# Twelve tile buffers on chip, and the first two stores issued by ScalarE on its own queue

## The diff under test

There are 12 buffers, and load 11 waits only until VectorE has taken tile 1's second row tap, since tile 1's normalised image lies where tile 11 and the space behind it go. ScalarE issues stores 0 and 1 from its own list, SyncE the 12 loads and the other ten stores. To make room, the buffers of normalised images overlap more tightly in `work`, tile 1's row sums go to PSUM, tiles 2 and 5 are normalised in three parts of which two fit at a time, and the diagonals of TensorE are made for one tile at a time. A second path (`run_off_plan`), not taken with these inputs, is adapted too and left out below.

```diff
-SLOTS = 11
+SCRATCH = 256
+SLOTS = 12
...
-        tiles = sb("tiles", [P, SLOTS, HW])
+        tiles_room = sb("tiles", [P, LAST_SLOT + WIDE_SIZE])
...
         def slot(t):
-            return t if t < SLOTS else slot(STORE_ORDER[t - SLOTS])
+            return t
...
         def normed_flat(t):
-            at = sum(NORMED[:BUFFER[t]])
-            return work[:, at:at + 1 + (H - SHIFT[t][0]) * PITCH[t]]
+            if t == 1:
+                return tiles_room[:, LAST_SLOT:LAST_SLOT + normed_size(t)]
+            return work[:, NORMED_AT[t]:NORMED_AT[t] + normed_size(t)]
...
         def rowblur(t):
-            if t in TENSOR_ROWS:
+            if t in TENSOR_ROWS or t == 1:
                 return rowblur_ps[:].rearrange("p n y x -> p (n y) x")
...
         @block.sync
             def load(t):
-                if t >= SLOTS:
-                    sp.wait_ge(stored[STORE_ORDER[t - SLOTS]], 16)
+                if t == TILES - 1:
+                    sp.wait_ge(last_slot_free, 1)
...
-            for t in range(SLOTS):
-                load(t)
-            for t in STORE_ORDER[:2]:
-                store(t)
-            for t in range(SLOTS, TILES):
+            for t in range(TILES):
                 load(t)
             for t in STORE_ORDER[2:]:
                 store(t)
...
         @block.tensor, row_taps(t, part)
-                pe.wait_ge(diagonals_done, 2 * len(TENSOR_ROWS))
-                wait_normed(pe, t)
-                if n:
-                    wait_blurred(pe, TENSOR_ROWS[n - 1])
+                pe.wait_ge(diagonals_done, 2 * (n + 1))
+                wait_normed(pe, t, part)
+                wait_blurred(pe, TENSOR_ROWS[n - 1] if n else 1)
...
                 row_taps(2, 0)
                 row_taps(2, 1)
+                row_taps(2, 2)
...
         @block.scalar
+            def normalise(t, part=0):
+                n = rank(t)
+                if part == 0:
+                    shift_of(t)
+                    act.wait_ge(edge_done, n + 1)
+                elif part == 2:
+                    wait_rows(act, t, 0)
...
+            def store(t):
+                wait_blurred(act, t)
+                act.dma_start(out[t], tiles[:, slot(t), :]).then_inc(stored[t], 16)
...
                 normalise(1)
                 mean_pass(6)
+                store(0)
                 square_pass(6)
                 root(2)
-                normalise(2)
+                normalise(2, 0)
+                normalise(2, 1)
                 root(4)
                 normalise(4)
                 mean_pass(7)
+                store(1)
                 square_pass(7)
+                normalise(2, 2)
                 mean_pass(8)
                 square_pass(8)
                 root(5)
                 mean_pass(10)
-                normalise(5)
+                normalise(5, 0)
+                normalise(5, 1)
...
                 normalise(8)
+                normalise(5, 2)
...
         @block.vector
+            def free_last_slot(t):
+                wait_rows(dve, t)
+                dve.sem_inc(last_slot_free, 1)
...
                 zero_edge(1)
-                make_diagonals()
-                blur(0, {2: [(zero_edge, 2)]})
+                zero_edge(2)
+                make_diagonals(2)
+                blur(0, {2: [(zero_edge, 4)]})
...
-                blur(1, {0: [(spread, 2)], 2: [(zero_edge, 4), (finish, 2)], 3: [(spread, 3)]})
+                blur(1, {0: [(spread, 2)], 1: [(free_last_slot, 1)], 2: [(finish, 2)], 3: [(spread, 3)]})
...
-                blur(2, {2: [(finish, 5), (zero_edge, 5), (zero_edge, 3), (zero_edge, 7)], 3: [(spread, 4)],
-                         4: [(finish, 3)]})
+                blur(2, {2: [(finish, 5), (zero_edge, 5), (zero_edge, 3), (zero_edge, 7), (make_diagonals, 5)],
+                         3: [(spread, 4)], 4: [(finish, 3)]})
...
-                   dynamic_dma_scratch_size=1024)
+                   dynamic_dma_scratch_size=SCRATCH)
```

More of the change, by code:

```diff
@@ L50 @@
 NORM_ORDER = [0, 1, 2, 4, 5, 3, 7, 8, 9, 10, 6, 11]
-BUFFER = {0: 0, 1: 1, 2: 0, 4: 1, 5: 0, 3: 2, 7: 1, 8: 2, 9: 1, 10: 2, 6: 0, 11: 1}
+NORMALISE_ORDER = [(0, 0), (1, 0), (2, 0), (2, 1), (4, 0), (2, 2), (5, 0), (5, 1), (3, 0), (7, 0), (8, 0), (5, 2),
+                   (9, 0), (10, 0), (6, 0), (11, 0)]
+BEFORE = {4: 0, 5: 2, 3: 4, 7: 4, 8: 3, 9: 5, 10: 5, 6: 5, 11: 8}
+THIRDS = 3
 STORE_ORDER = [0, 1, 4, 2, 3, 7, 8, 5, 9, 10, 6, 11]
@@ L111 @@
 assert NORM_ORDER == [t for r in range(len(ROUNDS)) for t in round_tiles(r)[1]] == EARLY_TILES + LAST_TILES
-assert NORM_ORDER[:TILES - SLOTS] == STORE_ORDER[:TILES - SLOTS]
+assert set(STORE_ORDER[:2]) == {0, 1} <= set(EARLY_TILES)
 def norm_shift_blur(nc, x, tables, plan_row, identity, out):
@@ L123, in norm_shift_blur, with normed_size, behind @@
     PITCH = [W - c + 1 for _, c in SHIFT]
-    NORMED = [1 + max((H - SHIFT[t][0]) * PITCH[t] for t in range(TILES) if BUFFER[t] == n)
-              for n in range(1 + max(BUFFER.values()))]
-    BLURRED = max((H - SHIFT[t][0]) * PITCH[t] for t in VECTOR_ROWS)
+    def normed_size(t):
+        rows = H - SHIFT[t][0]
+        return 1 + (2 * rows // THIRDS if t in TENSOR_ROWS else rows) * PITCH[t]
+    def behind(t):
+        return NORMED_AT[t] + normed_size(t) - 1
+    LAST_SLOT = (TILES - 1) * HW
+    NORMED_AT = {t: 0 for t in (0, 4, 3, 8, 11)}
+    NORMED_AT[7] = behind(3)
+    BLURRED_AT = max(normed_size(t) for t in (0, 4))
+    C_AT = BLURRED_AT + max(normed_size(t) - 1 for t in VECTOR_ROWS if t != 1)
+    NORMED_AT.update({t: C_AT for t in TENSOR_ROWS + [9]})
+    NORMED_AT[10] = behind(9)
+    NORMED_AT[6] = behind(10)
+    assert behind(7) < BLURRED_AT
     WIDE = W + 1
-    WORK = max(sum(NORMED) + BLURRED, 2 * (1 + H * WIDE))
+    WIDE_SIZE = 1 + H * WIDE
+    MOVES_AT = WIDE_SIZE
+    WORK = C_AT + max(normed_size(2), behind(6) + 1 - C_AT)
     BANK = 512
@@ L134, in norm_shift_blur @@
     MOVES_READY = 3 + 5 * BITS + 1
+    assert MOVES_AT + BITS * 3 * PAIRS <= WORK
     ctx = ExitStack()
@@ L167, in norm_shift_blur @@
         bit = sb("bit", [P, PAIRS])
-        spare = sb("spare", [P, max((1 + 2 * len(TENSOR_ROWS)) * P, BITS * 3 * PAIRS)])
+        diagonal = sb("diagonal", [P, 3, P])
         unread = sb("unread", [P, HW], f8)
@@ L196, in norm_shift_blur @@
         tensor_rows = sem("tensor_rows")
+        last_slot_free = sem("last_slot_free")
         col_taps = sem("col_taps")
@@ L199, in norm_shift_blur @@
         moved = sem("moved")
-        moves = spare[:, 0:BITS * 3 * PAIRS].rearrange("p (i m n) -> p i m n", i=BITS, m=3)
-        diagonal = spare[:, 0:(1 + 2 * len(TENSOR_ROWS)) * P].rearrange("p (n q) -> p n q", q=P)
+        wide_cleared = sem("wide_cleared")
+        tiles = tiles_room[:, 0:TILES * HW].rearrange("p (n e) -> p n e", e=HW)
+        moves = work[:, MOVES_AT:MOVES_AT + BITS * 3 * PAIRS].rearrange("p (i m n) -> p i m n", i=BITS, m=3)
         row = work[0:1, 0:6 * PAIRS].rearrange("p (k n) -> p k n", k=3)
@@ L230, in normed_flat, with wide_flat, wide @@
         def normed_flat(t):
-            at = sum(NORMED[:BUFFER[t]])
-            return work[:, at:at + 1 + (H - SHIFT[t][0]) * PITCH[t]]
+            if t == 1:
+                return tiles_room[:, LAST_SLOT:LAST_SLOT + normed_size(t)]
+            return work[:, NORMED_AT[t]:NORMED_AT[t] + normed_size(t)]
         def by_rows(flat, start, t):
-            return flat[:, start:start + (H - SHIFT[t][0]) * PITCH[t]].rearrange("p (y x) -> p y x", x=PITCH[t])
+            return flat[:, start:start + normed_size(t) - 1].rearrange("p (y x) -> p y x", x=PITCH[t])
         def rowblur(t):
-            if t in TENSOR_ROWS:
+            if t in TENSOR_ROWS or t == 1:
                 return rowblur_ps[:].rearrange("p n y x -> p (n y) x")
[L242 to L247, removed]
+            return by_rows(work, BLURRED_AT, t)
+        def wide_flat(t, a):
+            room, at = (work, 0) if a == 0 else (tiles_room, 0 if t in LAST_TILES else LAST_SLOT)
+            return room[:, at:at + WIDE_SIZE]
+        def wide(t, a, start=1):
+            return wide_flat(t, a)[:, start:start + H * WIDE].rearrange("p (y x) -> p y x", x=WIDE)
         def seen(t):
@@ L261, in parts, with normed_parts, wait_normed, wait_rows @@
             return 2 if t in TENSOR_ROWS else 1
+        def normed_parts(t):
+            return THIRDS if t in TENSOR_ROWS else 1
         def wait_blurred(engine, t):
             engine.wait_ge(blurred[t], parts(t))
-        def wait_normed(engine, t):
-            engine.wait_ge(normed_done, rank(t) + 1)
-        def wait_rows(engine, t, part=-1):
+        def wait_normed(engine, t, part=-1):
+            engine.wait_ge(normed_done, NORMALISE_ORDER.index((t, part % normed_parts(t))) + 1)
+        def wait_rows(engine, t, third=-1):
             if t in TENSOR_ROWS:
-                engine.wait_ge(tensor_rows, parts(t) * TENSOR_ROWS.index(t) + part % parts(t) + 1)
```

(141 more changed lines are left out.)

## What the kernel has to compute

```python
def conv(inp, offset):                      # depthwise: each channel by itself
    off_round = jnp.round(offset)           # one (x, y) shift for 8 channels, multiples of 16 here
    out = _displace(inp, off_round)         # shift the 64x64 image, zeros come in
    frac = offset - off_round               # the rest goes into a 3x3 Gaussian
    dx, dy = field_x + frac_x, field_y + frac_y
    kern = jnp.exp(-(dx * dx + dy * dy) / (2.0 * 0.5 ** 2))
    kern = kern / jnp.sum(kern)
    return conv_general_dilated(out, kern, padding=1, feature_group_count=384)

def _gn(v, G=32, eps=1e-5):                 # group norm: 12 channels x 64 x 64, no affine
    ...
    return ((g - m) / jnp.sqrt(s + eps)).reshape(v.shape)

# x: (32, 384, 64, 64) f32, offset: (48, 2)
return x + conv(_gn(x), offset)
```

## Where the time went without the edit

| | before |
|---|---|
| median of three runs | 157.33 us |
| the profiled execution | 157.63 us, its span 155.8 us |
| spans of the 8 cores | 152.7 to 155.8 us |
| DMA moved | 25.27 MB read, 25.17 MB written, 324 GB/s over the span |
| share of the 16 DMA engines | 95.1% (queue q1) |
| VectorE busy | 118.8 us (76%) |
| ScalarE busy | 79.1 us (51%) |
| TensorE busy | 49.0 us (31%) |

### One profiled run, no edit

One profiled execution on the slowest core, in us unless ns is written; L12 is line 12 of the kernel. 1 busy time (PEld: TensorE's weight loads), 2 busy tenths in 40 slices (PEclk: granted clock), 3 DMA queues, 4 the chain that ended last, 5 costly groups with the idle time before them and its releaser, 6 DMA issues.

```text
span 155.8 us, 1007 instructions; the slowest of 8 cores (152.7 to 155.8 us)
## 1 busy us (share of the span) xinstructions
PE 49.0 (31%) x296; PEld 31.2 (20%) x296; DVE 118.8 (76%) x202; ACT 79.1 (51%) x68; POOL 0.2 (0%) x4
## 2 busy tenths in 40 slices
PE   0000000310031401499999336999404100000000
PEld 0000000210031401454443325555204100000000
DVE  2007899996999669999999999999997699980000
ACT  3001300008999999959999999679403343000000
POOL 0000000000000000000000000000000000000000
PEclk9999999999999999999999955699955555555555
DMA  4999999999999999999999989999999999999971
GB/s 114 261 270 338 338 337 337 360 341 320 349 366 324 353 337 349 349 341 400 391 257 223 328 278 435 362 353 351 353 349 374 345 341 349 345 337 339 358 271 55
DMA packets 3755, 50.54 MB, mean 324 GB/s; under 512 B 545, under 2 KB 674, under 8 KB 674
## 3 DMA queue, kind: packets, MB, share of 16 engines
q1 hardware_dynamic: 3456, 50.33, 95.1%
q10 hardware_dynamic: 290, 0.10, 0.3%
HBM read 25.27 MB, written 25.17 MB: 324 GB/s over the span
## 4 chain that ended last, share of the span: by engine, by line
DVE 67%; issue 11%; DMA 7%; ACT 4%; DVEq 0%; ACTq 0%
DVE tiles L671 18%; DVE pieces L573 14%; DVE tiles L667 12%; DVE work L652 8%; DMA work<-plan_row 7%; DVE work L646 7%; ACT work L444 3%; DVE mask L558 1%; DVE mean_var L580 1%; ACT shift L431 1%; DVE apart L603 1%; DVE scale L612 1%; DVE apart L600 1%; DVE var_i L605 0%; DVE nmean_g L598 0%
## 5 line engine op out<-in xcount | busy, mean ns | idle before, releaser
L418 ACT ACTIVATE unread<-tiles,nmean_i 128x4096 fp8e4<-128x4096 f32 x7 | 26.0, 3708 | 0.2
L671 DVE SCALAR_TENSOR_TENSOR tiles<-work,ratio,tiles 128x1568 f32<-128x1568 f32 (+13 forms) x20 | 25.1, 1254 | 0.5
L411 ACT ACTIVATE unread<-tiles 128x4096 fp8e4<-128x4096 f32 x7 | 25.2, 3606 | 0.2
L573 DVE BATCH_NORM_STATS2 pieces<-tiles 128x6 f32<-128x512 f32 x40 | 24.4, 677 | 0.0
L312 PE MATMUL nmean_ps<-nmean_i,mask 128*64 128x1 f32 x112 | 8.4, 222 | 48.7 <-DVE m_i L585 31.7
L312 PEld LDWEIGHTS nmean_ps<-nmean_i,mask 128*64 128x64 f32 x112 | 8.0, 180 | 49.5 <-DVE m_i L585 31.7
L444 ACT ACTIVATE work<-tiles,shift,scale 128x1536 f32<-128x1536 f32 (+7 forms) x12 | 17.5, 1456 | 0.4
L646 DVE SCALAR_TENSOR_TENSOR work<-work,ratio 128x1568 f32<-128x1568 f32 (+6 forms) x10 | 12.8, 1280 | 6.3 <-ACT work L444 5.9
L312 PE MATMUL var_ps<-var_i,mask 128*64 128x1 f32 x112 | 8.6, 244 | 27.3 <-DVE var_i L605 20.6
L424 ACT ACTIVATE std<-var_ps,tapsum_eps,tapsum 128x1 f32<-128x1 f32 x12 | 4.1, 341 | 23.9 <-PE var_ps L312 23.8
L312 PEld LDWEIGHTS var_ps<-var_i,mask 128*64 128x64 f32 x112 | 7.7, 210 | 28.8 <-DVE var_i L605 21.1
(11 more groups left out here) (40 smaller groups left out, 28.2 us busy)
## 6 DMA issues: line engine op xcount, KB each, us to landing
tiles<-x SPq DMA_DIRECT2D x12, 2048.0 KB, 36.6
out<-tiles SPq DMA_DIRECT2D x12, 2048.0 KB, 15.3
spare<-identity ACTq DMA_DIRECT2D x1, 64.0 KB, 17.6
table<-tables ACTq DMA_DIRECT2D x1, 36.0 KB
work<-plan_row ACTq DMA_DIRECT2D x1, 0.6 KB
```

What stands on the lines that cost most here:

```text
L411: nc.scalar.activation(unread[:], tiles[:, slot(t), :], ACT.Identity, scale=-1.0 / HW, accum_out=nmean_i[:, t:t + 1], saturate=False).then ...
L418: nc.scalar.activation(unread[:], tiles[:, slot(t), :], ACT.Square, bias=nmean_i[:, t:t + 1], accum_out=m2_i[:, t:t + 1], saturate=False). ...
L573: nc.vector.bn_stats(pieces[:, i, :], pieces_of(t)[:, i, :]).then_inc(pieces_done, 1)
L671: ins = nc.vector.scalar_tensor_tensor(y, b, ratio[:, (tap + 1) // 2, 2 * t + 1:2 * t + 2], y, ALU.mult, ALU.add)
```

## On the chip

The kernel now needs 3.1% more time.

The changed kernel takes 162.15 us (median of four runs, 162.07 to 163.11) against 157.25 us before: ratio 1.0307, 95% interval 1.0257 to 1.0358, 4.9 us slower. The profiled execution took 163.11 us, its slowest core a span of 161.3 us; all eight cores are slower (158.8 to 161.3 us against 152.7 to 155.8).

The account below looks back on a forecast made before the run. The DMA engines were taken to bound the kernel, only just. 157.3 + 2.3 for the late load + 0.3 for the rest - 1.1 for the hole and the wait's lost part gave 158.8 us, range 156.6 to 160.3.

Parts of the forecast that it names:

- VectorE would wait 2 us or a little more: Before tile 9's statistics at 68.70 us: VectorE waits for the late load 9, entered in the sum as + 2.3 us.
- ten tiles through at 65.2 us: Loads from 60 us on: 19.1 MB moved by then, at 365 GB/s ten tiles (21.0 MB) are through at 65.2 us.
- ScalarE reaches it after mean_pass(6), at about 56 to 59 us: ScalarE's list: store 0 is reached at about 56 to 59 us, while loads 8 to 10 are still moving.
- If the queues share the engines, load 9 ends when eleven tiles have moved: Load 9 beside store 0: it ends after eleven tiles (23.1 MB), at 71.0 us, not after ten, at 65.2.
- From tile 2's store on, VectorE releases the stores hardly sooner than the queue wants them: Stores from tile 2's on: DMA engines bind only just, their share falling to 0.89 before VectorE's last tap at 94.58 us.
- no gap behind to take it up: VectorE after tile 9's statistics: it works in order, with no idle time to absorb the wait of 2 us or more.
- for the hole and for what of the wait doesn't reach the end: End of the kernel: - 1.1 us for the removed hole of load 11 and the part of VectorE's wait not reaching the end.
- the forecast's price of nearly one for one: End of the kernel: a microsecond of VectorE before 94 us is nearly a microsecond at the end.
- The hole of load 11 buys little: Load 11's wait for store 0: bytes sent earlier only empty the queue sooner; the hole was put at 1 us.
- + 0.3 for the rest: ScalarE's two DMA issues and four more normalise pieces, about 1.2 us by 90 us, partly beside the wait: + 0.3 us.

## Review

### Why the prediction missed: the right wait, a quarter of its size, at twice its price

The change is 4.9 us slower (162.15 against 157.25 us) because ScalarE's stores of tiles 0 and 1 share the DMA engines with load 9 and make VectorE stand 9.6 us for it at 68 us. With the stores issued 21 and 6 us later and all else of the change kept, the wait was gone and the kernel took 154.95 us; with nothing but the two stores moved to ScalarE in the kernel before, VectorE waited 9.2 us and it took 161.95 us. The forecast was 158.8 us, range 156.6 to 160.3. The direction held, and so did the wait for load 9. Its size was a quarter of the measured one and its price at the end about double, so two errors partly cancelled: that the miss is only 3.4 us is luck.

- **"VectorE would wait 2 us or a little more": the term that was mis-sized, 2.3 us where 9.6 were measured.** The error of 7.3 us has four parts. First, 2.7 us: the arrival of load 9 was worked out from bytes moved (ten tiles through at 65.2 us), but a load counts when its last piece has landed, and that was 67.9 us in the kernel before. The trace of before has this number (issued at 6.8 us, 61.1 us to landing), and the forecast didn't look it up. Second, 1.7 us: store 0 was counted as 5.8 us (2.10 MB at 365 GB/s). With store 1 kept out of the way until 74.6 us, store 0 alone made load 9 7.5 us late (75.4 against 67.9 us); 2.4 MB more had moved by its landing, and from 60 us on the rate was 326 GB/s. Third, 2.6 us: only store 0 was counted. Store 1 goes out at 68.85 us, its packets begin at 73.8, and with it load 9 lands at 78.0 us. Fourth, 0.3 us: VectorE was at that point at 68.4 us, not 68.7. 2.3 + 2.7 + 1.7 + 2.6 + 0.3 is 9.6.
- **"ScalarE reaches it after mean_pass(6), at about 56 to 59 us": it goes out at 53.4 us**, and store 1, behind a mean pass that starts at 70.3 us, at 68.85. A DMA issue in ScalarE's list doesn't wait for the pass written ahead of it. For store 0 the forecast's sum stays as it is, since all of it is ahead of load 9's end either way. For store 1 the place matters: where the list put it behind the square pass, which has a semaphore wait on the mean pass, it went out at 74.6 us.
- **"If the queues share the engines, load 9 ends when eleven tiles have moved": the sharing is shown, the count was short.** When load 9 landed in the changed kernel 25.1 MB had moved, and not the 23.1 MB of eleven tiles; in the kernel before it was 21.7 MB and not the 21.0 of ten. The Trainium skill, "DMA: Bandwidth & Descriptors", section "Queues, rings and completion order", says that each DMA engine takes turns between its queues, a packet at a time. The trace agrees: from 60 to 65 us ScalarE's queue moved 0.95 MB and SyncE's 0.72, from 73.8 to 78 us 0.85 and 0.77 MB. Its section "Rules for kernel authors" says that spreading DMAs over several issuing engines brings no bandwidth; here it brought none (334 and 331 GB/s in the two halves of 60 to 70 us with both queues at work, 344 and 344 with one), and it took away the order.
- **"From tile 2's store on, VectorE releases the stores hardly sooner than the queue wants them", and "no gap behind to take it up": wrong for the kernel before.** A DMA share of 0.89 was read as a drained queue. It wasn't: at 94.6 us, when tile 2's store went out, tile 4's was still moving and landed at 100.9 us, and tile 2's took 12.8 us to land. The windows say the same: from 95 us on 20.0 MB still moved, nine and a half tiles where the forecast counted nine. At tile 5's store the landing took 12.2 us, where the changed kernel took 7.2: some 5 us stood in the queue. With 8.6 us of extra VectorE work in the kernel before, the time rose by 4.8 only. So the forecast's last term, - 1.1 us "for the hole and for what of the wait doesn't reach the end", would have had to be about - 5. This error worked against the first: a true 9.6 us at the forecast's price of nearly one for one would have given some 166 us.
- **"The hole of load 11 buys little" (1 us in the forecast): 2.5 us were gained without it, but by what isn't isolated.** The hole is the stretch from 80 to 85 us in the kernel before, where 184 GB/s moved while load 11 waited for the buffer of tile 0; filling it to 350 GB/s would be worth 0.8 MB or 2.4 us (an estimate). With both stores late the hole is gone and the kernel took 154.95 us against 157.41, 2.5 us less, though its last store went out 1.5 us later. That the hole alone accounts for it isn't shown: no run filled it with all else kept, and with the two stores early it was gone as well without a gain.
- **"+ 0.3 for the rest" (extra pieces of normalise, diagonals) was too small.** With the wait gone the last store went out 1.5 us later than before, 1.2 us of it after 69 us; waits of VectorE of 0.5 us for ScalarE and 0.2 us for TensorE in tile 2 are part of it.

So the change has two parts that depend on each other. Issuing the stores beside the loads costs 7.2 us in the new kernel (162.15 against 154.95 us) and 4.5 us in the old one (161.95 against 157.41 us). The rest of the change, twelve buffers above all, gains nothing on top of the early stores (162.15 against 161.95 us); together with stores issued late by ScalarE it is 2.5 us faster than the kernel before.

### What to carry to other kernels

A store issued from a second queue isn't "beside" the loads but between them: each load still out lands later by the bytes that go with it, and the first load with a margin smaller than that stops the engine that wants it. Read the margin from the landing of that load, not from an average of bytes. To know what a late engine costs at the end, compare how long a store takes to land in the busy stretch (12.2 us here) with how long it takes when hardly anything is queued ahead (7.2 us): the difference is the backlog that hides the delay. Without that backlog the cover is gone too: in the changed kernel a wait of 6.5 us cost 5.4, in the old one 8.6 us cost 4.8.

### What the runs showed of the hardware

- ScalarE's DMA issues went out ahead of the queued pass before them: at 53.36 us for a place behind a mean pass that began at 55.24, at 68.85 us for one that began at 70.31. Behind the square pass, which waits on a semaphore, store 1 went out at 74.56 us, as that pass began (74.55 us). To hold a DMA behind a pass it needs such a wait.
- A load's landing trails the bytes: by the windows ten tiles' bytes were through at about 65.5 us (320 GB/s up to there), and the tenth load landed at 67.9, when 21.7 MB had moved instead of 21.0.
- Two queues with work shared the DMA engines about evenly (0.95 and 0.72 MB in 5 us, 0.85 and 0.77 MB in 4.2 us), without more bandwidth. The packets of a store on ScalarE's queue began 3 to 5 us after its issue (53.4 and 57.7 us, 68.85 and 73.8 us in the changed kernel).
- A 2.10 MB store took 7.1 to 7.4 us from issue to landing where the store ahead of it landed about 1 us after its issue (tile 5's, five kernels), 8.1 to 8.9 us where the queue had been empty for some 2 to 4 us (tile 2's, issued at 101.7 to 104.2 us in the four kernels with a wait or a delay on VectorE), and 12 to 17 us for the last five stores of the kernel before.
